# A recurrent block and a mixture of experts in one kernel: the passage between them rewoven, routed outputs moved by one step, final add moved into the transfer

### Which function is being tuned?

```python
# first block, H = 1536
u = einsum('ntc,hc->nth', x, W_in)
gate, xh = split(u, 2, axis=-1)
xh = causal_depthwise_conv(xh, conv_w, conv_b)
g = einsum('nth,gh->ntg', xh, W_gates) + b_gates
forget, inp = split(g, 2, axis=-1)
alpha = exp(-8 * softplus(forget_base) * sigmoid(forget))
xs = sqrt(1 - alpha ** 2 + 1e-06) * sigmoid(inp) * xh
h = rglru_scan(alpha, xs)
out = einsum('nth,dh->ntd', gelu(gate) * h, W_out)
# second block, E = 8, D = F = 1024
scores = softmax(xt @ gate_w.T)
idx = top_k(scores + gate_b, 2)[1]
cw = sum(one_hot(idx, E) * take_along_axis(scores, idx)[..., None], axis=1)
h1 = einsum('td,efd->etf', xt, w1) + b1
h3 = einsum('td,efd->etf', xt, w3) + b3
y = einsum('etf,edf->etd', swiglu(h1 * h3), w2) + b2
routed = einsum('te,etd->td', cw, y)
shared = swiglu((xt @ sw1.T + sb1) * (xt @ sw3.T + sb3)) @ sw2.T + sb2
out = routed + shared
```

### What was edited?

- Shared groups (0,0), (0,1), (0,2) stand before stage 7's output product, (1,0), (1,1), (1,2) behind it; the rows they need (tiles 4 to 6) are brought into `xn2T` by three transfers that transpose, issued in stage 7. Tile 7's rows are written to `xn2k` on chip and transposed by TensorE (4 row blocks in place of 16).
- The logits come after (1,2). The routing's VectorE work is cut into eight parts, one ahead of each of several shared groups.
- The first half's banks of PSUM are six in a ring in place of seven; two banks alternate for transposes.
- Output products of a block stand behind two hidden groups of the next block in place of one, and the order of the weight pieces follows.
- The first half's result is written to `out` at once; the final add is done by the transfer (`accum_op`) in place of GpSimd. Gathers have 8 buffers in place of 3.

The diff, cut to its core (left out: places where only an index became a list, the output product's code, which became a function, and the bodies of the routing's parts):

```diff
+NG = 8
...
-    seq += [("w", 7, t, h) for t in range(4) for h in range(2)]
...
-NRING = 7
+NRING = 6
...
+LAST = {}
...
+        xn2T = fsb("xn2T", [128, KD, NT], BF16)
...
+        xn2k = fsb("xn2k", [128, NTT, D], BF16)
...
-        y0 = zsb("y0", [128, 3, D], F32)
-        y1 = zsb("y1", [128, 3, D], F32)
-        x1t = zsb("x1t", [128, 3, D], F32)
+        zsb("gapZ", [128, KD * NT], BF16)
+        y0 = zsb("y0", [128, NG, D], F32)
+        y1 = zsb("y1", [128, NG, D], F32)
...
         for b in range(NB):
-            PIECES.append((b, 0))
+            PIECES += [(b, 0), (b, 1)]
             if b > 0:
                 PIECES += [(b - 1, 8), (b - 1, 9)]
-            PIECES += [(b, m) for m in range(1, 8)]
+            PIECES += [(b, m) for m in range(2, 8)]
...
-        PAIRS = [("s", m, tt, hf) for m in range(8) for tt in range(4) for hf in range(2)]
+        SHARED = [(0, 0), (0, 1), (0, 2), (1, 0), (1, 1), (1, 2), (0, 3), (1, 3)]
+        SHARED += [(m, tt) for m in range(2, 8) for tt in range(4)]
+        PAIRS = []
+        for m, tt in SHARED:
+            if (m, tt) == (1, 0):
+                PAIRS += [("w", t) for t in range(4)]
+            PAIRS += [("s", m, tt, hf) for hf in range(2)]
...
         for b in range(NB):
-            PAIRS += hsteps(b, 0)
+            PAIRS += hsteps(b, 0) + hsteps(b, 1)
             if b > 0:
                 PAIRS += [("y", b - 1, u) for u in range(BLOCKS[b - 1][0] // 128)]
-            for m in range(1, 8):
+            for m in range(2, 8):
...
-        GROUPS = [("s", m, tt) for m in range(8) for tt in range(4)]
+        GROUPS = [("s", m, tt) for m, tt in SHARED]
...
         BSEQ = []
-        for m in range(8):
-            for tt in range(4):
-                BSEQ.append(("g", ("s", m, tt)))
-                if m == 6:
-                    BSEQ.append(("tr", 0, tt))
-            if m == 0:
+        for m, tt in SHARED:
+            if (m, tt) == (1, 0):
+                BSEQ += [("w", t) for t in range(4)]
+            elif (m, tt) == (0, 3):
+                BSEQ += [("trb", j) for j in range(12, NTT)] + [("lg",)]
+            BSEQ.append(("g", ("s", m, tt)))
+            if (m, tt) == (0, 3):
+                BSEQ.append(("ex",))
+            elif (m, tt) == (2, 2):
                 BSEQ.append(("rk",))
-            elif m == 1:
+            elif (m, tt) == (3, 1):
                 BSEQ.append(("cw",))
+            elif m == 6:
+                BSEQ.append(("tr", 0, tt))
         for b in range(NB):
-            BSEQ.append(("g", ("h", b, 0)))
+            BSEQ += [("g", ("h", b, 0)), ("g", ("h", b, 1))]
             if b > 0:
                 BSEQ += [("y", b - 1, u) for u in range(BLOCKS[b - 1][0] // 128)]
-            for m in range(1, 8):
+            for m in range(2, 8):
                 BSEQ.append(("g", ("h", b, m)))
                 if b + 1 < NB and 0 <= m - 2 < BLOCKS[b + 1][0] // 128:
...
+        def wbanks(st, t):
+            if st == 7:
+                b = 2 * (PN[("w", t)] % 3)
+                return b, b + 1
+            return BANK[("w", st, t, 0)], BANK[("w", st, t, 1)]
         def wait_pair(t, key):
             i = PN[key]
-            if i >= 3:
+            if i < 3:
+                for b in (2 * i, 2 * i + 1):
+                    k, st, mi = LAST[b]
+                    t.wait_ge(a_th, 24 * st + 2 * mi + (k == "i") + 1)
+            else:
                 prev = PAIRS[i - 3]
                 if prev[0] in ("s", "h"):
                     t.wait_ge(*REL[prev])
+                elif prev[0] == "w":
+                    t.wait_ge(v_x1, 8 * 3 + 2 * prev[1] + 2)
                 elif prev[0] == "y":
                     t.wait_ge(a_y, UN[(prev[1], prev[2])] + 1)
...
                 else:
                     v.wait_ge(g_r, LN[("ln2", st, t)] + 1)
-                    if n >= 1:
-                        v.wait_ge(s_x2o, 16 * n)
+                    if st == 7:
+                        rows = xn2k[:, n, :]
                     else:
-                        v.wait_ge(s_b2s, 48)
-                    op(v.tensor_scalar(out=xn2s[:], in0=xr[:, s, :], scalar1=mv[:, 2, t, 0:1],
+                        rows = xn2s[:]
+                        if n >= 1:
+                            v.wait_ge(s_x2o, 16 * n)
+                        else:
+                            v.wait_ge(s_b2s, 48)
+                    op(v.tensor_scalar(out=rows, in0=xr[:, s, :], scalar1=mv[:, 2, t, 0:1],
...
-                elif st == 7:
-                    for what, t in W_STEPS:
-                        w_step(st, what, t)
...
             for i, gk in enumerate(GROUPS):
-                if i == 6:
-                    part2()
-                if i == 10:
-                    for q in range(2):
-                        v.wait_ge(p_cw, q + 1)
-                        op(v.tensor_copy(out=cwT[:, 1024 * q:1024 * q + 1024], in_=tbf[q][0:10, :]), v_cwT)
+                if gk == ("s", 1, 0):
+                    for what, t in W_STEPS[:11]:
+                        w_step(7, what, t)
+                elif gk == ("s", 1, 1):
+                    w_step(7, *W_STEPS[11])
+                elif gk == ("s", 0, 3):
+                    logits()
+                elif gk == ("s", 1, 3):
+                    best()
+                elif gk == ("s", 2, 0):
+                    second()
+                elif gk == ("s", 2, 1):
+                    weights()
+                elif gk == ("s", 2, 3):
+                    ranks()
+                elif gk == ("s", 3, 0):
+                    blocks()
+                elif gk == ("s", 3, 1):
+                    slots()
+                elif gk == ("s", 3, 2):
+                    owners()
+                elif gk == ("s", 3, 3):
+                    weights_t()
                 chain(i)
                 if i > 0:
                     close(i - 1)
...
                 op(a.copy(out=xnT[:, :, 128 * t:128 * t + 128],
-                          in_=tbf[1].rearrange("p (k n) -> p k n", k=KD)), a_tr)
+                          in_=tbf[i % 2].rearrange("p (k n) -> p k n", k=KD)), a_tr)
...
-            for j in range(NTT):
-                a.wait_ge(p_trb, j + 1)
-                op(a.copy(out=xn2T[:, :, 128 * j:128 * j + 128],
-                          in_=tbf[j % 2].rearrange("p (k n) -> p k n", k=KD)), a_trb)
...
+                elif e[0] == "trb":
+                    j = e[1]
+                    a.wait_ge(p_trb, j - 11)
+                    op(a.copy(out=xn2T[:, :, 128 * j:128 * j + 128],
+                              in_=tbf[j % 2].rearrange("p (k n) -> p k n", k=KD)), a_trb)
+                elif e[0] == "ex":
+                    a.wait_ge(v_zr, 1)
+                    op(a.activation(out=ez[:], in_=lg[:], func=AF.Exp), a_exp)
...
-                    if i > 0:
-                        t.wait_ge(a_tr, i)
+                    if i >= 2:
+                        t.wait_ge(a_tr, i - 1)
                     for k in range(KD):
-                        mm = t.transpose(out=tbf[1][:, 128 * k:128 * k + 128],
+                        mm = t.transpose(out=tbf[i % 2][:, 128 * k:128 * k + 128],
...
-            t.wait_ge(v_x1, 32)
-            for j in range(NTT):
-                t.wait_ge(s_xk[j // 4], 16)
-                if j >= 2:
-                    t.wait_ge(a_trb, j - 1)
-                for k in range(KD):
-                    mm = t.transpose(out=tbf[j % 2][:, 128 * k:128 * k + 128],
-                                     in_=xn2k[:, j, 128 * k:128 * k + 128], identity=ident)
-                mm.then_inc(p_trb, 1)
-            t.wait_ge(a_trb, NTT)
-            t.wait_ge(s_gw, 16)
-            for j in range(NTT):
...
@@ -1111,6 +1172,10 @@
                 if e[0] == "g" and e[1][0] == "s":
                     _k, m, tt_ = e[1]
                     slot = piece(("sh", m))
+                    if tt_ < 3:
+                        t.wait_ge(s_xT[tt_], 16)
+                    else:
+                        t.wait_ge(a_trb, 4)
...
+                elif e[0] == "w":
+                    b0 = wait_pair(t, e)
+                    for h in range(2):
+                        wout(7, e[1], h, b0 + h)
+                elif e[0] == "trb":
+                    j = e[1]
+                    t.wait_ge(v_xn2, j + 1)
+                    if j < 14:
+                        t.wait_ge(a_tr, 32)
+                    else:
+                        t.wait_ge(a_trb, j - 13)
+                    for k in range(KD):
+                        mm = t.transpose(out=tbf[j % 2][:, 128 * k:128 * k + 128],
+                                         in_=xn2k[:, j, 128 * k:128 * k + 128], identity=ident)
+                    mm.then_inc(p_trb, 1)
+                elif e[0] == "lg":
+                    t.wait_ge(a_trb, 4)
+                    t.wait_ge(s_gw, 16)
+                    for j in range(3):
+                        t.wait_ge(s_xT[j], 16)
+                    for j in range(NTT):
+                        for k in range(KD):
```

(164 more changed lines are left out.)

78 lines of the change are left out of this document (23 added, 55 removed).

### What did one profiled run look like?

The page is one execution under the profiler, slowest core; times in us unless marked ns, Lnnn a source line. Parts: engine busy times, 40 slices in busy tenths (PEclk is TensorE's granted clock), DMA queues, the critical chain, the costliest instruction groups (busy, mean ns, idle before and its releaser), DMA issues.

```text
span 2542.7 us, 31400 instructions; the slowest of 8 cores (2497.0 to 2542.7 us)
## 1 busy us (share of the span) xinstructions
PE 2073.0 (82%) x10626; PEld 1019.8 (40%) x10626; DVE 1115.1 (44%) x1955; ACT 1015.5 (40%) x1500; POOL 501.5 (20%) x710
## 2 busy tenths in 40 slices
PE   4798989678897988821759999999999999999762
PEld 2343434233342433311424446464546465564310
DVE  5757757246567474530334443333232333333243
ACT  3577777464283563701212333232323233332222
POOL 3222121010211212040050011111112121110264
PEclk9899989888998999865879999999999999999976
DMA  9799999999582854259631146867778595965465
GB/s 187 127 162 123 145 154 130 140 158 134 155 132 83 169 97 133 50 119 155 99 153 63 46 104 187 250 196 239 229 210 246 185 267 174 265 183 165 151 230 181
DMA packets 113678, 405.29 MB, mean 159 GB/s; under 512 B 11889, under 2 KB 12385, under 8 KB 92658
## 3 DMA queue, kind: packets, MB, share of 16 engines
q0 software_dynamic: 71072, 286.67, 54.2%
q1 hardware_dynamic: 42450, 116.62, 15.2%
HBM read 476.21 MB, written 130.55 MB: 239 GB/s over the span
## 4 chain that ended last, share of the span: by engine, by line
PE 64%; DVE 12%; DMA 9%; issue 7%; ACT 4%; POOL 2%; another core or an unknown queue 2%; DVEq 0%; POOLq 0%; ACTq 0%; SPq 0%
PE pb L1101 34%; PE pb L1058 12%; PE pb L1159 7%; PE pb L1045 6%; DMA xt<-xin 3%; PE pb L1069 3%; DVE cacc L494 3%; DMA y<-y_d,slot 2%; DMA wi<-t_wig 2%; DVE m_a L523 2%; DMA xn2k<-xn_d 1%; DVE bn L455 1%; ACT m_f L878 1%; DVE bn L456 1%
## 5 line engine op out<-in xcount | busy, mean ns | idle before, releaser
L1101 PE MATMUL pb<-xsT,ring 128*128 128x512 bf16 (+1 forms) x3840 | 647.0, 329 | 0.0
L1101 PEld LDWEIGHTS pb<-xsT,ring 128*128 128x128 bf16 x3840 | 374.0, 98 | 259.5
L1058 PE MATMUL pb<-sxhA,wg 128*128 128x512 bf16 x1728 | 390.1, 388 | 0.1
L952 ACT ACTIVATE t<-pb,bias 128x512 f32<-128x512 f32 (+1 forms) x240 | 135.1, 587 | 433.9 <-PE pb L1101 429.3
L1101 PE MATMUL pb<-xn2T,ring 128*128 128x512 bf16 x1024 | 234.5, 389 | 29.1 <-issue 19.5
L1058 PEld LDWEIGHTS pb<-sxhA,wg 128*128 128x128 bf16 x1728 | 172.0, 100 | 208.9 <-issue 17.5
L769 DVE SCALAR_TENSOR_TENSOR t<-pb,bias,t 128x512 f32<-128x512 f32 (+1 forms) x120 | 75.2, 626 | 399.2 <-ACT t L952 359.0
L1045 PE MATMUL pb<-xnT,wi 128*128 128x512 bf16 x672 | 168.5, 409 | 79.9 <-DVE xr L549 41.0
L1159 PE MATMUL pb<-ring,a_r 128*128 128x512 bf16 x736 | 182.4, 413 | 47.5 <-DVE a_r L793 47.5
L1297 POOL DMA_INDIRECT ring<-t_w,blki x105 | 98.7, 940 | 514.8 <-PE pb L1101 479.3
L1101 PEld LDWEIGHTS pb<-xn2T,ring 128*128 128x128 bf16 x1024 | 101.1, 99 | 159.5 <-issue 46.9
(11 more groups left out here) (162 smaller groups left out, 2406.6 us busy)
## 6 DMA issues: line engine op xcount, KB each, us to landing
t_w<-w POOLq DMA_DIRECT2D x112, 512.0 KB, 48.2
y_d<-yo SPq DMA_DIRECT2D x46, 512.0 KB
xt<-xin SPq DMA_DIRECT2D x32, 512.0 KB, 9.5
wi<-t_wig SPq DMA_DIRECT2D x48, 256.0 KB, 5.2
xs_d<-xr SPq DMA_DIRECT2D x23, 512.0 KB, 30.8
xstg<-xs_d SPq DMA_DIRECT2D x46, 256.0 KB, 11.6
wg<-wgates POOLq DMA_DIRECT2D x24, 384.0 KB, 20.7
wi<-t_wix SPq DMA_DIRECT2D x36, 256.0 KB, 4.2
```

The source lines that it names most:

```text
L952: op(a.activation(out=dst[:, s, 0:n], in_=pb[2 * (PN[step] % 3)][:, c0:c0 + n], func=AF.Identity, bias=bias_of(gk, q), scale=1.0), sm_)
L1058: mm = t.matmul(pb[BANK[key]][:, :], wg[:, col, k, :], src[:, k, :], start=(k == 0), stop=(k == KH - 1))
L1101: mm = t.matmul(pb[b0 + o][:, c0:c0 + n], ring[:, slot, w:w + 128], src(k, n), start=(k == 0), stop=(k == KD - 1))
```

### How fast was the old version?

| what | value |
|---|---|
| time, median of 3 (lowest, highest) | 2543.4 us (2541.71, 2561.85) |
| profiled execution: its own time | 2544.21 us |
| profiled execution: span of the slowest core | 2542.7 us |
| spans of the 8 cores | 2497.0 to 2542.7 us |
| busy share of the span: PE / DVE / ACT / POOL | 82% / 44% / 40% / 20% |
| chain that ended last: PE / DVE / DMA / issue | 64% / 12% / 9% / 7% |
| end of the gate products of stage 7 (chain of waits) | 1063.2 us |
| first matmul of the shared expert (timeline) | 1226.4 us |

### What was expected?

TensorE idling for norms and reloaded rows, expert output products' waits and the last steps' three buffers were taken as the bounds. 2543 - 95 (passage) - 30 (experts) - 38 (last steps) + 6 (six banks) = 2386 us, range 2325 to 2445.

### What happened to the run time?

The edit saved 8.3% of the run time.

The kernel takes 2330.74 us (median of 4 runs, 2328.77 to 2340.44) against 2543.48 us: the ratio is 0.9173, with a 95% interval of 0.9141 to 0.9205. The profiled execution took 2330.32 us, with spans of 2278.1 to 2328.7 us on the 8 cores.

What follows compares the result with a forecast made beforehand.

Steps and rivals of the forecast that it cites:

- the passage: Last gate product to first expert product: TensorE loses some 121 of 166 us; gain taken 95 us.
- the experts: Expert blocks: a second hidden group covers most of the output products' 47.5 us idle time; gain 30 us.
- the cost of six banks: First half's x products, already idle 79.9 us, mostly on the output rows' release: loss 6 us.
- the six that are moved fill 44 us: Around stage 7's output product: six shared groups of 7.3 us each fill 44 us of TensorE's gap.
- the reload's removal: Same gap: taking tiles 4 to 6's reload off the path closes the rest, except norms and late weights or instructions.
- some 30 us of waits: Left in the gap: about 15 us for tile 7's norms, about 15 us for late weights or instructions.
- a new wait for weights: Expert blocks' output products: some of the idle time covered turns into waiting for weights; no separate size given.
- The last steps: After the experts, 148 us bound by three buffers; eight buffers and no POOL add give about 110 us: gain 38 us.
- The other side: Transposing transfers some 150 us late, x products' 41.0 us wait doubled: about 2590 us; slower by over 1%, chance 0.03.

### Why was the prediction right, and where its terms were off?

The direction, the stretches that would gain and the range (2325 to 2445 us around 2386) were right; the time, 2330.74 us, lies near the lower end. The forecast added up 157 us of gain, and 210 us of mean gain came, as the passage and the experts were sized too small and the cost of six banks too. That the time stayed inside the range is in part luck, since these errors offset each other: with the banks' loss at the forecast 6 us in place of 30, the time would lie near 2307 us (an estimate, 2330.74 less 24), and with seven banks the kernel did take 2301.5 us, both below 2325.

**The main cause: TensorE no longer waits for rows that go through DRAM in a crowd of other transfers.** The passage between the last gate product and the first expert product shrank by 128 us on the faster four cores (393.5 to 265.3 us), the largest part of the gain. Runs with parts put in or taken out divide it, in the order in which they are told here; another order wasn't run. With one wait added to the old kernel, so that the normed rows were reloaded before weights and tables were issued, the passage fell to 324.4 us and the kernel to 2478.2 us: 69 us of the 128 were the crowd, in which reloads of 1 MB took up to 88.8 us to land in place of at most 17.1. With the rows of tiles 4 to 6 brought by transposing transfers, tile 7's kept on chip, and the old order of the products, it fell to 282.6 us, 42 us more: the wait of 27.7 us for the reloads gives way to 12.2 us for tile 7's norms, a wait of 7.9 us for VectorE in the shared groups is gone, and TensorE is busy 13 us less, 9 of them in transposes, as twelve of sixteen blocks are gone. Which part of this step removed which of these wasn't tried one by one. The weaving of six shared groups around the output product gave the last 17 us in these traces; in the kernel's own time, 2344.0 us without it, the gain isn't clear of the noise.

**What the prediction had wrong in the passage.** It put the shared groups first, "so the six that are moved fill 44 us", and let the reload's removal close the rest. The runs turn this round: without the weaving the kernel took 2344.0 us, a ratio of 0.9187 (0.9156 to 0.9218) against 0.9173 (0.9141 to 0.9205). The six groups gained only what was left of the gap once the transfers were out of it. The sum of 95 us was too small by 33 us: TensorE's waits fell by 115 us, from 123.0 to 8.2, where 121 us were seen and some 30 us of waits for tile 7's norms and for late weights or instructions were taken off, of which the 8.2 us are all that came. TensorE's busy time in the passage fell by 18 us, 13 of them in transposes (15.2 to 2.4 us) and 3 in the output product (23.6 to 20.9 us, 414 to 379 ns each): there are fewer transposes, and the granted clock no longer falls (0.52 and 0.53 before, 0.94 and above after). The prediction named both, the blocks and the clock, but gave them no term. These are figures of two cores of the faster four; on the slower four TensorE idles some 30 us more, before the change as after it, and what it waits for there stays open.

The Trainium skill ("TensorE: Matmul & The Clock Gate", Part 1) says that an idle array falls to 1.2 GHz and returns to 2.4 GHz only after it has been busy again. The trace of the kernel before agrees: the granted clock was 1.00 around stage 7's output product, where TensorE was busy 17.7 of 20 us, then 0.53, about the lower level, over 55 us in which it did nothing, and 0.52 over the next 71 us, in which it was busy for 18.3.

**The output products two groups on: right mechanism, sized at less than half.** The forecast took 30 of the 47.5 us of idle time and feared a new wait for weights. The stretch lost 65.8 us, and with the one group put back alone it returned to 887.3 us from 821.5 and the kernel to 2402.6 us. The idle time fell by 43.3 us (47.5 to 4.2) and the products themselves by 18.7 us (182.4 to 163.7 us, 413 to 383 ns each), with the granted clock of the stretch at 1.00 in place of 0.97. The missing term is this second one: a wait of about 3 us in each of 15 blocks also slowed the products behind it. In one block of the kernel before, the first 4.2 us of output products after the wait ran at a granted clock of 0.59 and the next 4 us at 1.00; in 14 of the 15 blocks of that core 7 to 9 products took over 450 ns, and behind the first block's wait, as long as the others, none did. No wait for weights came: TensorE was busy 816.8 of 821 us.

**Six banks: right mechanism, sized at a fifth.** The forecast was a loss of 6 us; the first half grew by 30.1 us. With seven banks back and one for transposes the kernel took 2301.5 us, and the last gate product started at 1052.8 us in place of 1080.4 us. The wait of the x products for the banks of the output rows, 28.3 us before (mean of 8 cores), was 48.2 us with six banks and 23.5 us with seven. That is 20 of the 30.1 us. The other 10 are a term that the prediction lacked, as for the experts: the x products themselves run slower, 179.3 us with six banks against 169.5 before and 170.3 with seven, at a granted clock of 0.83 to 0.86 against 0.90 to 0.92 and 0.89 to 0.92 in the three stages of core 2 where the output product is woven in. The run moved a bank from the transposes back to the ring, so it prices the exchange and not the one bank alone. So this part of the change took back about 28 us of what the others gave.

**The last steps: right.** The forecast was 38 us from eight buffers and the add that left GpSimd; 44.9 us came (167.8 to 122.9 us). With four buffers the stretch took 153.4 us, so most of it, 30.5 us, was the step from four buffers to eight. The other 14.4 us lie between three buffers with the add on GpSimd and four with the add in the transfer, and weren't parted.

**The other side.** The named way to lose was that the transposing transfers land 150 us late and the x products' wait of 41.0 us doubles, for about 2590 us (2386 + 150 + 41 would be 2577). The wait did grow, as told above; the transfers were not late. They landed within 14.0 us of their issue on every core; on core 7 it took 6.6 to 8.4 us, in a stretch where little else was under way, and they were complete some 40 us before the first shared group, at 1086.1 us, asked for them (the row gives the issue times, then the landing):

```profile
L1496 SPq DMA_TRANSPOSE xn2T<-xn_d x3: 4544/5172/5828, 1024.2 to 1035.4; - x3
...
DMA to landing us min/median/max: 6.6/7.9/8.4
```

### What carries over to other kernels?

Before work is rewoven into a gap, look at what the awaited transfers stand in line with: in this kernel one wait that held back transfers not yet needed took 69 us off, four times the 17 us that the weaving gave in the traces. Count a short wait of TensorE that comes back in every block at more than its own length: here 47.5 us of idle time went with 18.7 us of slower products. And a buffer taken from one stage for another's sake has to be costed at the consumer that gives it back late: moving one PSUM bank of seven from the ring to the transposes cost 28 us here.

### What did the runs show of the hardware?

In every profile one group of four cores took 25 to 34 us longer in the passage, before and after the change and in each experiment: cores 0 to 3 in six of the profiles, 4 to 7 in the profile after the change. There TensorE runs single matmuls with up to 3 us between them, released by nothing that the profile shows, while the rows are scattered by expert. The chain of waits after the change, on core 7 (start, length, what):

```profile
1243.44 0.59 PE pb L1162
1244.04 1.58 issue
1245.61 0.58 PE pb L1162
1246.20 2.33 issue
1248.52 0.59 PE pb L1162
1249.11 3.05 issue
```

The stretch 1240 to 1277 us of that core, busy by engine, has the clock back at the lower level and the transfers at 243 GB/s; the other four cores scatter the same number of rows without these gaps. The cause wasn't tried and stays open.

```profile
1240.00:1277.00 37.00, 7.63 (x15) 1.50 (x15) 2.11 (x4) 1.21 (x2) 22.06 (x23) 0.53 1.08 243
```

A transposing transfer landed about as soon as a plain one, but three in a row moved less than four plain ones: on core 7 after the change they took 17.8 us from the first issue to the last landing for 3 MB, and on core 3 of the old kernel with quiet queues four plain reloads of 1 MB took 18.6 us for 4 MB. The rows give the two stretches, transposing first; the last columns are clock, DMA share and GB/s.

```profile
1024.00:1043.00 19.00, 19.00 (x90) 8.61 (x88) 2.68 (x5) 10.85 (x14) 0.00 (x0) 1.00 0.86 167
1116.00:1135.00 19.00, 8.34 (x85) 6.87 (x86) 0.00 (x0) 8.98 (x10) 0.00 (x0) 0.62 0.72 222
```

The Trainium skill ("Advanced Engine Details and Errata", X-Bar Transpose) says that transposing transfers are as fast as plain ones. These numbers do not bear that out, 167 GB/s at a DMA share of 0.86 against 222 GB/s at 0.72, though no run has the two side by side in one kernel.
